# Low parts of w1 made by accumulating DMAs instead of GpSimd and VectorE subtractions

### What is the reference?

```python
h = tok(x)                                             # 1024 tokens, D = 192
h = h + attn(layernorm(h))
# in ffn(layernorm(h)): E = 8 experts, F = 768, the best K = 2 of each token
h1 = gelu(einsum('bnd,edf->bnef', x, w1) + b1)
y = einsum('bnef,efd->bned', h1, w2) + b2
ffn_out = einsum('bne,bned->bnd', comb, y)             # comb: two weights per token, else 0
return h + ffn_out + bk_scale * spec_out
```

### What does the change do?

The pieces of `w1` are loaded in pairs of experts directly into `w1al` and `w1bl`, and the raw buffers are gone. ScalarE makes all 16 high parts, negated, into `w1ah` and `w1bh[0:HI]`. GpSimd issues eight DMAs that add (`accum_op=ALU.add`) the negated high parts onto the loaded weights, which leaves the low parts. The second copy of `w1bh` is made by two plain DMAs of SyncE. The sign is taken back at the other operand: high parts of the rows `xg` are held negated too (`xan`, `xbb`), with positive copies (`xah`, `xbh`) for the products with low parts, one more ScalarE instruction for each block. ScalarE's `high_w1` calls are placed anew.

```diff
-        shared = sb("shared", [P, max(RAW * F, TOP * TILES * (P // 2 + BCOLS + BCOLS))])
-        raw = shared[:, 0:RAW * F].rearrange("p (a f) -> p a f", a=RAW)
+        shared = sb("shared", [P, TOP * TILES * (P // 2 + BCOLS + 3 * BCOLS // 2)])
         w1ah = sb("w1ah", [P, E, F], F32R)
-        w1al = sb("w1al", [P, E, F], F32R)
+        w1al = sb("w1al", [P, E, F])
         w1bh = sb("w1bh", [P, E, F], F32R)
-        w1bl = sb("w1bl", [HI + 2, E, F], F32R)
+        w1bl = sb("w1bl", [HI + 2, E, F])
...
             sp.wait_ge(S["t_sum"], 1)
-            for c in range(2 * E):
-                if c >= RAW:
-                    sp.wait_ge(S["p_lo"], c - RAW + 1)
-                for i in range(2):
-                    row = LO if c >= E else i * HI
-                    sp.dma_start(raw[i * HI:(i + 1) * HI, c % RAW, :],
-                                 w1[c % E, row:row + HI, :]).then_inc(d_raw[c % RAW], 16)
+            for g in range(PAIRS):
+                if g == PAIRS - 1:
+                    sp.wait_ge(S["v_h"], 2)
+                sp.dma_start(w1al[:, 2 * g:2 * g + 2, :],
+                             w1[2 * g:2 * g + 2, 0:LO, :].rearrange("e p f -> p e f")).then_inc(d_wa[g], 16)
+            sp.wait_ge(S["pe_vg"], 2)
+            for g in range(PAIRS):
+                sp.dma_start(w1bl[0:HI, 2 * g:2 * g + 2, :],
+                             w1[2 * g:2 * g + 2, LO:D, :].rearrange("e p f -> p e f")).then_inc(d_wb[g], 16)
+            for g in range(2):
+                sp.wait_ge(S["a_hi"], E + 4 * g + 4)
+                sp.dma_start(w1bh[HI:P, 4 * g:4 * g + 4, :].bitcast(F32), w1bh[0:HI, 4 * g:4 * g + 4, :].bitcast(F32)).then_inc(S["d_dup"], 16)
...
-            pool.wait_ge(S["t_sum"], 1)
-            for c in range(2 * E):
-                e = c % E
-                if c > 0:
-                    pool.wait_ge(S["p_lo"], c)
-                if c == E:
-                    pool.wait_ge(S["pe_vg"], 2)
-                    for i, b in enumerate((b1h, b1l)):
-                        pool.dma_start(w1bl[HI + i:HI + i + 1].rearrange("o e f -> o (e f)").rearrange(
-                            "o (p n) -> o p n", p=BR), b[:, :]).then_inc(S["d_bias"], 16)
-                if c in BY_DVE:
-                    pool.wait_ge(S["v_lo"], BY_DVE.index(c) + 1)
-                    pool.sem_inc(S["p_lo"], 1)
-                    continue
-                pool.wait_ge(d_raw[c % RAW], 32 * (c // RAW + 1))
-                hi = (w1ah if c < E else w1bh)[:, e, :]
-                if c % 2 == 0:
-                    pool.tensor_copy(hi, raw[:, c % RAW, :]).then_inc(S["p_hi"], 1)
-                    pool.wait_ge(S["p_hi"], c // 2 + 1 - sum(i < c for i in BY_DVE))
-                else:
-                    pool.wait_ge(S["a_hi"], c // 2 + 1)
-                k = P if c < E else HI
-                pool.tensor_tensor((w1al if c < E else w1bl)[0:k, e, :], raw[0:k, c % RAW, :],
-                                   hi[0:k].bitcast(F32), ALU.subtract).then_inc(S["p_lo"], 1)
+            for g in range(PAIRS):
+                pool.wait_ge(S["a_hi"], 2 * g + 2)
+                pool.dma_start(w1al[:, 2 * g:2 * g + 2, :], w1ah[:, 2 * g:2 * g + 2, :].bitcast(F32),
+                               accum_op=ALU.add).then_inc(S["d_lo"], 16)
+            pool.wait_ge(S["pe_vg"], 2)
+            for i, b in enumerate((b1h, b1l)):
+                pool.dma_start(w1bl[HI + i:HI + i + 1].rearrange("o e f -> o (e f)").rearrange(
+                    "o (p n) -> o p n", p=BR), b[:, :].bitcast(F32)).then_inc(S["d_bias"], 16)
+            for g in range(PAIRS):
+                pool.wait_ge(S["a_hi"], E + 2 * g + 2)
+                pool.dma_start(w1bl[0:HI, 2 * g:2 * g + 2, :], w1bh[0:HI, 2 * g:2 * g + 2, :].bitcast(F32),
+                               accum_op=ALU.add).then_inc(S["d_lo"], 16)
             pool.wait_ge(S["pe_o"], 2)
-            pool.wait_ge(S["p_lo"], 2 * E)
             pool.memset(rows_last, 1.0).then_inc(S["p_ones"], 1)
...
             def high_w1(c):
-                act.wait_ge(d_raw[c % RAW], 32 * (c // RAW + 1))
-                act.activation((w1ah if c < E else w1bh)[:, c % E, :], raw[:, c % RAW, :],
-                               ACT.Copy).then_inc(S["a_hi"], 1)
+                e = c % E
+                if c < E:
+                    act.wait_ge(d_wa[e // 2], 16)
+                    act.activation(w1ah[:, e, :], w1al[:, e, :], ACT.Copy, scale=-1.0).then_inc(S["a_hi"], 1)
+                else:
+                    act.wait_ge(d_wb[e // 2], 16)
+                    act.activation(w1bh[0:HI, e, :], w1bl[0:HI, e, :], ACT.Copy, scale=-1.0).then_inc(S["a_hi"], 1)
...
-                    high_w1(1)
+                    high_w1(0)
                     high_rows(1, b4)
                 act.wait_ge(S["pe_vg"], f + 1)
                 act.activation(gw[:, half[f], :].rearrange("p (a b) g -> p a b g", b=2), vg[:, :, :, D:VG],
                                ACT.Gelu).then_inc(S["a_gelu"], 1)
                 if f == 0:
                     take_values(0)
+                    high_w1(1)
+                    high_w1(2)
+                else:
                     high_w1(3)
             act.wait_ge(S["s_alpha"], 16)
@@ -601,36 +599,43 @@
             for f in range(2):
                 act.wait_ge(S["v_gsub"], f + 1)
                 act.activation(gw[:, half[f], :], gw[:, half[f], :], ACT.Exp).then_inc(S["a_gexp"], 1)
+            high_w1(4)
             high_w1(5)
+            high_w1(6)
...
+            act.wait_ge(S["p_hb"], 2)
             for f in range(2):
                 act.wait_ge(S["a_vp"], f + 1)
                 act.activation(vps[:, half[f], :], vp[:, half[f], :], ACT.Copy,
                                scale=sig[:, 3:4]).then_inc(S["a_vps"], 1)
             high_w1(7)
+            high_w1(8)
+            high_w1(9)
             for f in range(2):
                 act.wait_ge(S["v_csub"], f + 1)
                 act.activation(ct[:, half[f], :], ct[:, half[f], :], ACT.Exp).then_inc(S["a_cexp"], 1)
                 if f == 0:
-                    high_w1(9)
+                    high_w1(10)
+                    high_w1(11)
             for f in range(2):
                 act.wait_ge(S["pe_AT"], f + 1)
                 act.activation(AT[:, half[f], :].rearrange("p t n -> p (t n)"), (b0, b1)[f],
                                ACT.Copy).then_inc(S["a_AT"], 1)
                 if f == 0:
-                    high_w1(11)
+                    high_w1(12)
+                    high_w1(13)
             for f in range(2):
                 deviation(f, f + 4)
                 act.wait_ge(S["v_nmr"], f + 3)
                 norm_rows(hb, f)
                 act.wait_ge(S["pe_h2T"], f + 1)
                 act.activation(hnTa[:, cols[f]], (b7, b4)[f], ACT.Copy).then_inc(S["a_hT"], 1)
-                high_w1(13 + 2 * f)
+                high_w1(14 + f)
...
-                act.activation(xah[:, :], b7[:, 0:P], ACT.Copy).then_inc(S["a_xh"], 1)
-                act.activation(xbb[0:HI, :], b7[0:HI, P:2 * P], ACT.Copy).then_inc(S["a_xh"], 1)
-                act.wait_ge(S["a_xh"], b * 3 + 2)
-                act.activation(xbh[0:HI, :], xbb[0:HI, :].bitcast(F32), ACT.Copy).then_inc(S["a_xh"], 1)
+                act.activation(xan[:, :], b7[:, 0:P], ACT.Copy, scale=-1.0).then_inc(S["a_xh"], 1)
+                act.activation(xbb[0:HI, :], b7[0:HI, P:2 * P], ACT.Copy, scale=-1.0).then_inc(S["a_xh"], 1)
+                act.wait_ge(S["a_xh"], b * 4 + 2)
+                act.activation(xah[:, :], xan[:, :].bitcast(F32), ACT.Copy, scale=-1.0).then_inc(S["a_xh"], 1)
+                act.activation(xbh[0:HI, :], xbb[0:HI, :].bitcast(F32), ACT.Copy, scale=-1.0).then_inc(S["a_xh"], 1)
...
-            def split_w1(c):
-                dve.wait_ge(d_raw[c % RAW], 32 * (c // RAW + 1))
-                hi = (w1ah if c < E else w1bh)[:, c % E, :]
-                link(dve.tensor_copy(hi, raw[:, c % RAW, :]))
-                k = P if c < E else HI
-                dve.tensor_tensor((w1al if c < E else w1bl)[0:k, c % E, :], raw[0:k, c % RAW, :],
-                                  hi[0:k].bitcast(F32), ALU.subtract).then_inc(S["v_lo"], 1)
             make_h(0)
             norm(h, 0, 2)
             make_h(1)
@@ -829,8 +826,6 @@
                 dve.tensor_copy(k1[:, cols[f]], b5[HI:P, :]).then_inc(S["v_qk"], 1)
                 if f == 0:
                     low_rows(1, b4)
-                else:
-                    split_w1(4)
                 dve.wait_ge(S["a_gelu"], f + 1)
                 g = gw[:, half[f], :]
@@ -851,8 +846,6 @@
             link(dve.tensor_tensor(sig[:, 4:5], sig[:, 1:2], sig[:, 3:4], ALU.mult))
             dve.sem_inc(S["v_sig"], 1)
-            dve.wait_ge(S["pe_vg"], 2)
-            split_w1(8)
             dg = diag.unsqueeze(1).broadcast_to([P, HALF, P])
             def masked_scores(f):
@@ -955,7 +948,6 @@
             link(dve.tensor_scalar(sloti[:, 1, :], sloti[:, 0, :], P - 1, None, ALU.bitwise_and))
```

(31 more changed lines are left out.)

### What does the profiler show before the change?

One profiled execution on the slowest core, in us unless ns is written; L12 is line 12 of the kernel. 1 busy time (PEld: TensorE's weight loads), 2 busy tenths in 40 slices (PEclk: granted clock), 3 DMA queues, 4 the chain that ended last, 5 costly groups with the idle time before them and its releaser, 6 DMA issues.

```text
span 262.9 us, 4135 instructions
## 1 busy us (share of the span) xinstructions
PE 193.5 (74%) x1067; PEld 166.5 (63%) x1068; DVE 157.6 (60%) x462; ACT 81.7 (31%) x185; POOL 112.8 (43%) x136
## 2 busy tenths in 40 slices
PE   3987787279997454661269998889999898898800
PEld 2986674148876343561138987779879787787700
DVE  4599997696766998637877664333433334333203
ACT  3133161526646135231053323233224222232000
POOL 5000053464754772541352454565556554554220
PEclk9999997557998978555557999999999999999955
DMA  6999005102443935388900112222201312223026
GB/s 169 402 409 291 2 0 139 40 0 64 123 133 102 171 107 151 95 266 247 308 17 17 25 30 39 34 30 32 42 20 30 44 30 45 30 30 42 4 55 190
DMA packets 21251, 26.34 MB, mean 100 GB/s; under 512 B 3529, under 2 KB 16807, under 8 KB 21240
## 3 DMA queue, kind: packets, MB, share of 16 engines
q1 hardware_dynamic: 17128, 22.52, 28.6%
q0 software_dynamic: 4112, 3.69, 9.5%
HBM read 22.21 MB, written 4.33 MB: 101 GB/s over the span
## 4 chain that ended last, share of the span: by engine, by line
DVE 32%; DMA 31%; PE 17%; issue 11%; ACT 3%; POOL 2%; SPq 1%; POOLq 1%; DVEq 1%
DMA sums<-g_sb,cur 24%; DVE early L715 4%; DVE g_sb L1039 3%; DVE early L723 3%; DVE early L708 3%; DMA attn<-in_mult_w_dram 2%; DMA xg<-hn_rows,cur 2%; DVE hn L801 2%; POOL cur L462 1%; DMA attn<-sums 1%; DMA shared<-in_w_dram 1%; DVE attn L886 1%; DVE shared L964 1%; DVE early L770 1%; PE psT L1117 1%
## 5 line engine op out<-in xcount | busy, mean ns | idle before, releaser
L1322 PE MATMUL psE<-attn,qk 128*128 x240 | 43.2, 330 | 1.3 <-DVE qk L1034 1.3
L1322 PEld LDWEIGHTS psE<-attn,qk 128*128 128x128 f32 x240 | 38.5, 190 | 2.4 <-issue 1.5
L466 POOL DMA_INDIRECT sums<-g_sb,cur x20 | 32.0, 1601 | 16.6 <-POOL cur L462 16.6
L661 ACT ACTIVATE qk<-psT 128x384 f32<-128x384 f32 x40 | 19.2, 480 | 48.2 <-PE psT L1315 47.1
L1039 DVE TENSOR_SCALAR g_sb<-psE,wslot 128x192 f32<-128x192 f32 x20 | 8.4, 418 | 36.5 <-DMA sums<-g_sb,cur 36.2
L448 POOL DMA_INDIRECT xg<-hn_rows,cur x19 | 19.1, 1007 | 15.2 <-POOL cur L454 15.2
L1117 PE MATMUL psT<-early,X 128*128 128x193 f32 (+1 forms) x128 | 25.0, 354 | 0.4 <-DMA X<-in_pixels_dram 0.4
L1117 PEld LDWEIGHTS psT<-early,X 128*128 128x128 f32 (+1 forms) x128 | 23.7, 210 | 0.9 <-DMA X<-in_pixels_dram 0.9
L1034 DVE COPY qk<-psT 128x384 f32<-128x384 f32 x40 | 20.4, 553 | 1.9 <-PE psT L1315 1.8
L1027 DVE TENSOR_TENSOR xal<-bank,xah 128x128 fp32r<-128x128 f32 x21 | 6.1, 292 | 23.8 <-ACT xbb L655 23.8
L1303 PE MATMUL psT<-w1ah,xah 128*128 x40 | 17.7, 443 | 1.0 <-ACT xbh L658 1.0
(11 more groups left out here) (332 smaller groups left out, 434.0 us busy)
## 6 DMA issues: line engine op xcount, KB each, us to landing
shared<-in_w_dram SPq DMA_DIRECT2D x32, 192.0 KB, 3.3
attn<-in_w_dram SPq DMA_DIRECT2D x8, 576.0 KB, 6.8
X<-in_pixels_dram SPq DMA_DIRECT2D x6, 512.0 KB, 10.3
attn<-in_mult_w_dram SPq DMA_DIRECT2D x6, 480.0 KB, 9.8
X<-in_pixels_dram SPq DMA_DIRECT2D x2, 384.0 KB, 4.4
hn_rows<-hn SPq DMA_DIRECT2D x2, 384.0 KB, 2.7
sums<-hb SPq DMA_DIRECT2D x2, 384.0 KB, 4.1
attn<-sums SPq DMA_DIRECT2D x4, 192.0 KB, 3.0
```

The costliest lines, as they stand in the source:

```text
L466: pool.indirect_dma_start(sums, bass.IndirectOffsetOnAxis(cur[:, 1:2], 0), ysb[:, :], None, bounds_check=last_row, oob_is_err=False, compu ...
L661: act.activation(hg[:, part * FH:(part + 1) * FH], (b0, b1)[part][:, 0:FH], ACT.Gelu_apprx_tanh).then_inc(S["a_ge"], 1)
L1322: mm = pe.matmul(b4[:, 0:D], hT[:, c, :], w2s[:, bass.ds(e * FC + c, 1), :], start=(c == 0), stop=(c == FC - 1))
```

### How fast was the old version?

| | |
|---|---|
| median of 3 executions | 264.7 us |
| profiled execution, its own time | 264.72 us |
| its span | 262.9 us |
| mean granted clock of TensorE | 0.853 of full speed |
| PE busy | 193.5 us (74%) |
| DVE busy | 157.6 us (60%) |
| POOL busy | 112.8 us (43%) |
| ACT busy | 81.7 us (31%) |
| moved by DMA | 26.34 MB |

### What happened to the run time?

The edit cost 1.3% of the run time.

The changed kernel takes 267.9 us (266.95 to 269.66, 4 executions) where the kernel before takes 265.0 us (a fourth execution beside the three whose median was 264.7): 1.013 times as long, 95% interval 1.0081 to 1.0178. The forecast was 257.5 us.

The account below looks back on a forecast made before the run. VectorE's attention chain was taken to bound the time before the loop, the scatter into `sums` the loop. 264.7 - 3.6 - 3.5 - 3 + 3 = 257.6 us; predicted 257.5 us, range 252.5 to 263.5.

Parts of the forecast that it names:

- Masked scores at 79 us, 3.6 us gained: Attention before the loop: without the wait on w1's split, group weights ready at about 79 us, 3.6 us gained.
- Without GpSimd's subtractions VectorE is faster by 3.5 us to the end of the softmax: Attention: VectorE's instructions no longer stretch while GpSimd subtracts, 3.5 us less up to the softmax's end.
- 3 us more in the last norm: Last norm before the experts: without GpSimd's arithmetic, 3 us less.
- Only 3 us given back for the larger DMA volume: Before the experts: duplication (1.6 MB) and accumulation (4.7 MB) end just ahead of w2's loads, costing 3 us.
- TensorE already waits for w2 in the kernel before: Start of the experts: TensorE's 1.57 us in "issue" at 132.33 us taken as a wait for w2's loads.
- The loop unchanged by ScalarE's fourth instruction for each block: Loop: the scatter into `sums` is 68% of the chain; the added ScalarE instruction lies beside it and costs nothing.
- The way to a slower kernel: Before the experts: slow accumulating DMAs keep TensorE waiting for low parts until about 140 us; 271 us; slower 0.11.

### Why was the prediction wrong?

The forecast was 257.5 us, about 7 us faster; the kernel became about 3 us slower. The main cause: the load of w2, the experts' second matrix, lands at 136.07 us, so that TensorE starts the experts at 138.05 instead of 133.91 us although the arithmetic before them is done 7.4 us earlier. Two things delay the load. The DMAs that add and duplicate the parts of w1 fill the 16 DMA engines (share 1.00 from 70 to 136 us), and SyncE's queue issues the stores and w2 only behind the second duplication, at 105 us. With half of w2 loaded the kernel took 262.0 us, 5.9 us less. With the adding DMAs cut to a few bytes and the duplications issued by GpSimd instead of SyncE it took 257.0 us, 2.6% less than before.

- **Masked scores at 79 us, 3.6 us gained, as VectorE no longer splits a piece of w1 ahead of them.** Too large. They start at 81.04 instead of 82.64 us, 1.6 us gained. TensorE had been left out: its score products run to 78.6 us, and the transposes of the group weights stand behind them.
- **Without GpSimd's subtractions VectorE is faster by 3.5 us to the end of the softmax.** Right. The softmax ends at 91.17 instead of 96.86 us, 5.7 us earlier, 1.6 of them by the earlier start and 4.1 by shorter instructions (the second half's four multiplies take 0.90 us, before 2.51). In the trace before, the three places where VectorE's instructions stretch end at 88.78, 93.03 and 96.86 us, each within 0.4 us of the end of a GpSimd subtraction (88.76, 92.95 and 96.51 us). No run took GpSimd's work away alone.
- **3 us more in the last norm, for the same reason.** Mis-sized. The second half's transposes start at 101.45 instead of 108.85 us, 7.4 us earlier, so 1.7 us came here. The eight products with the values took 2.93 us where they had taken 1.57: the granted clock was 0.50 from 92 to 96 us (1.2 GHz, the lower of TensorE's two levels), having fallen while TensorE was busy without a break from 90 to 92 us, and in the kernel before 1.00 from 98 to 100 us. Altogether 7.4 of the 10.1 us came that were counted up to here.
- **Only 3 us given back for the larger DMA volume.** This is the step that failed. The arithmetic's 7.4 us were given back and 4.1 us more, 11.5 us in all. The prediction named 1.6 MB of duplication and 4.7 MB of additions, took only "their last parts" to "fall just ahead of w2", and gave no working for its 3 us. Measured, the additions cost 29 us of all 16 engines and the duplications about 8 us. Against that the other DMAs of the stretch from 70 to 136 us took about 12 us less: SyncE's queue went from 58.0% to 51.6% of 66 us although it now carries the duplications. Of w1 it loads 1.6 MB there, where it was 4.1 MB. On balance the engines' work in the stretch rose by 26 us, from 40 to 66. The kernel before had 24 us of it free up to 134 us. To keep the 7.4 us, w2 would have had to land that much earlier, and only about 17 us would have been free (an estimate from these shares). The 9 us left over are most of the 11.5, and w2, last in line, took them.
- **TensorE already waits for w2 in the kernel before, read from 1.57 us in "issue" at 132.33 us.** Misread. Such an entry of 1.6 to 2.0 us stands ahead of the first block in all eight traces, also where the gather of the first rows is last. What could be read from the kernel before was closer: the DMA share is 1.10 up to 130 us, 0.97 from 130 to 131 us and 0.15 in the microsecond behind, so w2's load ended at about 131 us, some 1 us before the arithmetic (132.33 us). A second path with hardly any slack lay beside the one that was shortened.
- **Nothing said of SyncE's queue.** It stands 17.8 us before the second duplication, for ScalarE's last high part at 104.8 us, and the stores and all of w2 are behind it. With the adding DMAs cut to a few bytes and this order kept the engines fell idle from 93 to 105 us, and the kernel took 264.6 us; with the duplications moved to GpSimd and the additions kept whole it took 269.6 us, as the engines were full. It takes both, the queue freed and less volume, and 8 us less are enough: with the duplications left out and the additions whole w2 was off the chain too, and the first block started at 128.28 us. (That kernel took 264.2 us for all that; a part of it is its product on 64 partitions, 437 ns instead of 338, forty times in the loop.)
- **The loop unchanged by ScalarE's fourth instruction for each block.** Right: 102.2 us before, 101.7 after, from the first scatter to the last.
- **The way to a slower kernel: additions so slow that TensorE waits for the low parts.** The right suspect, at 1.7 times the price of a plain copy, but the wrong wait: the last addition is issued at 105.05 us and none took over 16.2 us to land, so the low parts are there by about 121 us, 15 us before w2. With half of w2 loaded the first block started 6.7 us earlier.

The Trainium skill, "DMA: Bandwidth & Descriptors", section "Issuing engines are not separate DMA queues", says that DMAs of ScalarE, SyncE and GpSimd run on the same 16 engines and interleave whoever started them. The traces agree: moving the duplications to GpSimd's queue, with the additions whole, left the DMA engines full up to about 136 us (share 1.01 from 70 to 136 us).

How the 11.5 us divide between the additions, the duplications and SyncE's order stays open, since the effects don't add up; nor was it tried to issue w2 ahead of the second duplication with all else kept, or to move the additions ahead of 70 us.

### What carries over to other kernels?

Work moved from an arithmetic engine to the DMA engines is priced in engine time over the stretch in which it must be done, and set against the free share there (here 24 us free and 26 us added on balance); a shorter chain shortens that stretch and leaves less of it free (about 17 us here), and the load that must land last is what pays. Before shortening the chain, look for a second path that ends at the same place with little slack, such as a load whose last bytes land as the arithmetic ends. When one queue issues both a copy that waits for a late result and loads that don't need that result, test order and volume together: here the lighter DMAs alone brought the kernel only back to the time before (264.6 us) and the freed queue alone made it slower (269.6 us), but together they took 257.0 us.

### What did the runs show of the hardware that was not expected?

- An adding DMA between buffers of the core cost 1.7 times a plain copy of the same bytes: 29 against 16.6 us of all 16 engines for 4.7 MB (time of the packets, in engines that also carried other DMAs). Copying 64 partitions onto the other 64 cost about 8 us for 1.6 MB, 0.2 MB per us, where w2's loads ran at 0.33 MB per us.
- With the DMA share near 1, some of SyncE's instructions that issue a DMA took much longer. Two stores to `sums` took 1.29 us before, and also with the adding DMAs cut and the duplications moved, but 5.15 us in the changed kernel. With the additions whole and the duplications moved, one load of w2 held the queue 7.4 us. Others in the same stretch of the changed kernel took 0.5 us, and what holds an issue back is not shown.
- A matmul of 384 columns on 64 partitions, between others on 128 and 66, took 437 ns; on 66 and on 128 partitions it took 338 ns. TensorE's weight loads for it stood idle 10.4 us in all over 40 of them, in "issue", which those on 66 and on 128 partitions did not. The Trainium skill, "TensorE: Matmul & The Clock Gate", section "🎯 Why this matters for your kernels", has a single matmul on 32 partitions take the same time as one on 128. The 66-partition rows agree with that and the 64-partition rows do not. These were not single matmuls, and what makes the difference stays open.
